# 64-head attention: exponentials in two halves, weighted sums ordered by pairs of strips

## The diff under test

The transposes announce their first four blocks and their last four apart; ScalarE takes the exponential of each half by itself; TensorE does numerators and denominators of strips 0 and 1 after the first half, then those of strips 2 and 3 after the second. The number and the shapes of the matmuls are the same.

```diff
-                        after(dve, sem("x3_pt"), rr)
+                        after(dve, sem("x3_pt"), 2 * rr)
...
-                    act.wait_ge(sem("x3_pt"), rr + 1)
                     after(act, sem("x3_pv"), rr)
-                    nc.scalar.activation(pT[:].rearrange("p n q -> p (n q)"), p_ps, ACT.Exp,
-                                         scale=float(DK3) ** -0.5).then_inc(sem("x3_p"), 1)
+                    for h in range(2):
+                        act.wait_ge(sem("x3_pt"), 2 * rr + h + 1)
+                        nc.scalar.activation(pT[:, J3 * h:J3 * (h + 1)].rearrange("p n q -> p (n q)"),
+                                             p_ps[:, h * D:(h + 1) * D], ACT.Exp,
+                                             scale=float(DK3) ** -0.5).then_inc(sem("x3_p"), 1)
...
-                    after(pe, sem("x3_p"), rr)
+                    after(pe, sem("x3_p"), 2 * rr)
                     for n in range(2 * J3):
                         mm = nc.tensor.transpose(p_ps[:, n * P:(n + 1) * P], p32[:, n * P:(n + 1) * P], ident[:, :])
-                    mm.then_inc(sem("x3_pt"), 1)
+                        if n % J3 == J3 - 1:
+                            mm.then_inc(sem("x3_pt"), 1)
...
-                    pe.wait_ge(sem("x3_p"), rr + 1)
                     after(pe, sem("o_steps"), 2 * rr)
...
-                    for b in range(BT):
-                        tok = slice(b * C, (b + 1) * C)
+                    for h in range(2):
+                        pe.wait_ge(sem("x3_p"), 2 * rr + h + 1)
+                        strips = range(h * J3 // 2, (h + 1) * J3 // 2)
+                        for b in range(BT):
+                            tok = slice(b * C, (b + 1) * C)
+                            for u in range(2):
+                                for j in strips:
+                                    nc.tensor.matmul(num[32 * j:32 * j + 32, tok],
+                                                     vz[:, par, b, RG * r + j, 16 * u:16 * u + 32],
+                                                     pT[:, 2 * j + u, tok], start=u == 0, stop=u == 1)
                         for u in range(2):
-                            for j in range(J3):
-                                nc.tensor.matmul(num[32 * j:32 * j + 32, tok], vz[:, par, b, RG * r + j, 16 * u:16 * u + 32],
-                                                 pT[:, 2 * j + u, tok], start=u == 0, stop=u == 1)
-                    for u in range(2):
-                        for j in range(J3):
-                            mm = nc.tensor.matmul(den[32 * j:32 * j + 32, :], ones[:, 16 * u:16 * u + 32], pT[:, 2 * j + u, :],
-                                                  start=u == 0, stop=u == 1)
+                            for j in strips:
+                                mm = nc.tensor.matmul(den[32 * j:32 * j + 32, :], ones[:, 16 * u:16 * u + 32],
+                                                      pT[:, 2 * j + u, :], start=u == 0, stop=u == 1)
                     mm.then_inc(sem("x3_pv"), 1)
```

## The computation

```python
qh, kh, vh = proj(q, Wq, bq), proj(k, Wk, bk), proj(v, Wv, bv)   # (b, H, s, dk, M)
qh, kh, vh = (interfere(qh), interfere(kh), interfere(vh))
scores = jnp.einsum('bhqdm,bhkdm->bhqkm', qh, kh) / math.sqrt(dk)
weights = jax.nn.softmax(scores, axis=3)
out = jnp.einsum('bhqkm,bhkdm->bhqdm', weights, vh)
return out.reshape(b, s, dm) @ Wo.T + bo
```

## Where the time went without the edit

| what | value |
|---|---|
| median of the runs | 1376.2 us |
| the profiled execution, its own time | 1378.8 us |
| its span | 1376.9 us |
| TensorE matmul (PE) busy | 1262.5 us, 92% |
| VectorE (DVE) busy | 811.2 us, 59% |
| ScalarE (ACT) busy | 487.1 us, 35% |
| mean granted TensorE clock | 0.966 |
| projections of this stage, line 1222 | run from 588.7 us to about 1040 us |
| exponential, line 1190 | 64 times, mean 1024 ns |
| transposes, line 1254 | 512 times, mean 278 ns |

### Profiler output for the unedited kernel

One profiled execution on the slowest core, in us unless ns is written; L12 is line 12 of the kernel. 1 busy time (PEld: TensorE's weight loads), 2 busy tenths in 40 slices (PEclk: granted clock), 3 DMA queues, 4 the chain that ended last, 5 costly groups with the idle time before them and its releaser, 6 DMA issues. The chain is left out here.

```text
span 1376.9 us, 25599 instructions
## 1 busy us (share of the span) xinstructions
PE 1262.5 (92%) x8840; PEld 706.6 (51%) x8840; DVE 811.2 (59%) x1650; ACT 487.1 (35%) x1092; POOL 350.5 (25%) x836
## 2 busy tenths in 40 slices
PE   8599998989987799889999999999985999999997
PEld 2144555665545655345555555555542555555554
DVE  3776664656656454347766767788775344354534
ACT  3834445983447723312222232223224111111111
POOL 0643443242442423432122223332324000000000
PEclk9699998999999999999999999999988999999999
DMA  8500001370004200080000000000000000000000
GB/s 291 190 0 0 1 0 41 121 233 0 0 8 138 70 0 0 1 322 17 10 9 8 15 8 8 15 8 8 1 32 9 1 0 31 1 31 0 31 1 32
DMA packets 31659, 58.13 MB, mean 42 GB/s; under 512 B 4432, under 2 KB 7632, under 8 KB 31504
## 3 DMA queue, kind: packets, MB, share of 16 engines
q1 hardware_dynamic: 31600, 57.35, 12.5%
HBM read 53.14 MB, written 4.19 MB: 42 GB/s over the span
## 5 line engine op out<-in xcount | busy, mean ns | idle before, releaser
L121 POOL TENSOR_TENSOR held<-ln_const 1x1 f32<-1x1 f32 x272 | 53.5, 197 | 503.3 <-ACT scratch L136 491.6
L845 PE MATMUL ps<-wide,xnT 128*128 128x512 f32 x384 | 176.0, 602 | 0.0
L1450 DVE SCALAR_TENSOR_TENSOR sg<-ps,usc,sg 128x512 f32<-128x512 f32 x56 | 42.0, 751 | 167.4 <-ACT sg L1504 167.4
L1531 PE MATMUL ps<-xT,wf 128*128 128x512 f16 x336 | 127.9, 381 | 1.4 <-DVE xT L1417 1.4
L1546 PE MATMUL ps<-down_r,hid_r 128*128 128x512 f32 x448 | 123.5, 417 | 4.2 <-DVE hid_r L1456 4.1
L1532 PE MATMUL ps<-xT,wf 128*128 128x512 f16 x336 | 127.3, 379 | 0.0
L1504 ACT ACTIVATE sg<-ps,gsc 128x512 f32<-128x512 f32 x56 | 38.7, 690 | 250.5 <-PE ps L1532 250.5
L1190 ACT ACTIVATE pT<-ps 128x1024 f32<-128x1024 f32 x64 | 65.6, 1024 | 173.0 <-PE ps L1254 173.0
L1222 PE MATMUL ps<-wf,eT 128*128 128x512 f32 x256 | 124.4, 610 | 1.4 <-DVE vz L1090 1.4
L1032 POOL TENSOR_TENSOR kx<-kT,hmask 128x512 f32<-128x512 f32 x64 | 65.9, 1041 | 170.1 <-PE ps L1246 92.5
L845 PEld LDWEIGHTS ps<-wide,xnT 128*128 128x128 f32 x384 | 70.6, 193 | 72.3 <-issue 71.6
(11 more groups left out here) (191 smaller groups left out, 2185.4 us busy)
## 6 DMA issues: line engine op xcount, KB each, us to landing
eT<-in_ctxT SPq DMA_DIRECT2D x48, 256.0 KB, 2.7
erow<-in_ctx SPq DMA_DIRECT2D x32, 256.0 KB, 2.7
x<-in_x SPq DMA_DIRECT2D x2, 2048.0 KB, 13.2
out<-x SPq DMA_DIRECT2D x16, 256.0 KB, 2.0
wide<-in_gate_t SPq DMA_DIRECT2D x1, 3584.0 KB, 12.3
wide<-in_up_t SPq DMA_DIRECT2D x1, 3584.0 KB, 20.6
wf<-in_ctx SPq DMA_DIRECT2D x3, 1024.0 KB, 7.7
wide<-in_f_base SPq DMA_DIRECT2D x3, 1024.0 KB, 10.2
```

Source lines behind the costliest of these rows:

```text
L845: nc.tensor.matmul(bk(2 + par), xnT[:, par, k, :], wbase[ph][:, k, :], start=k == 0, stop=False)
L1531: nc.tensor.matmul(bk(b), w16, xT_parts[:, 0, k, :], start=k == 0, stop=False)
```

## Expected

The prediction took TensorE to bound the attention stage, busy 98.14 of 100 us. Two strips abreast instead of four would add 64 rounds x 0.69 = 44 us to about 1376 us, giving 1420 us, range 1400 to 1428 us.

## On the chip

The edit cost 1.5% of the run time.

| | before | after |
|---|---|---|
| median of the runs | 1376.29 us (1375.97 to 1376.76, 4 runs) | 1396.51 us (1395.85 to 1398.74, 4 runs) |
| ratio | | 1.0149, 95% interval 1.0132 to 1.0167 |
| span of the profiled execution | 1376.9 us | 1396.9 us |
| its own time | 1378.8 us | 1398.7 us |

The change costs 20.2 us, 1.5%. The forecast was 1420 us, range 1400 to 1428: the direction was right, the size twice too large.

The account below looks back on a forecast made before the run.

Parts of the forecast that it names:

- TensorE sets the pace: Attention stage: TensorE is busy 98.14 of 100 us at full granted clock, so extra TensorE time adds to the end directly.
- the exponential was not waited for: Before the weighted sums: the exponential ends at 710.97 us, TensorE begins them 1.33 us later; gain about zero.
- the strips are the cost: Weighted sums: the new order offers two strips at a time instead of nearly four abreast, 1.78 us a round instead of 1.02.
- 1.72 us of work: One round's weighted sums: the time of its matmuls with two strips abreast; one after the other they would take 3.44 us.
- 0.16 us of loss: One round's weighted sums: 1.02 us before against a perfect 0.86 four abreast; the same loss assumed for the new order.
- 0.1 us where the second pair of strips overlaps the first: Mid-block: last sums of strips 0 and 1 overlap the first of strips 2 and 3, saving about 0.1 us a round.
- shaded the result to 0.69 us more: Each of 64 rounds: 0.76 us added, lowered to 0.69 because TensorE may let more of the second half start early.
- the way to be wrong (strips queued each by itself): Weighted sums: deep queues for each strip keep four strips busy, time stays about 1376 us; within 0.2%: chance 0.07.
- perhaps 1 us in the last tile: Last tile: with no projection to hide behind, the half exponentials could gain perhaps 1 us.

## Review

### Why the prediction was right in direction and twice too large

**The cause of the slowdown.** The new order takes TensorE from four 32-column strips at work together to two, in the first and in the last third of each block of weighted sums. Each block of weighted sums went from 1.022 to 1.492 us, 64 times, in a stage where TensorE is busy 98% of the time, so 30.1 us were added to its path. With the new order alone, under one whole exponential, the kernel took 1400.68 us (before, in the same runs, 1376.03) and the 52 steady rounds in the middle of the 64 took 376.23 us, exactly as with the whole change (before: 351.77). With the half exponentials alone it took 1374.88 us (ratio 1.000, 0.9985 to 1.0016).

**What was right.** That TensorE sets the pace and added TensorE time reaches the end: in the 52 rounds its busy time grew by 24.48 us and the stretch by 24.46. That the exponential was not waited for: after the change its halves end 1.78 us before the weighted sums begin. That the strips are the cost.

**What was wrong: the overlap between the halves of the block.** The prediction counted 1.72 us of work for a round with two strips abreast, added 0.16 us of loss, took off 0.1 us where the second pair of strips overlaps the first, and shaded the result to 0.69 us more in each round. Measured: 0.470 us more. The overlap is 1.72 + 0.16 - 1.49 = 0.39 us, four times what was taken off.

The trace shows why: the denominators of strips 0 and 1 and the numerators of strips 2 and 3 run beside each other. In these traces a strip's matmul starts ahead of earlier ones of other strips; it is held back only while a pass that stands before it in the program finds three passes already waiting on its own strip. The numerators of strips 0 and 1 are eight passes each with four denominator passes behind them, so strips 2 and 3 have to wait for the first denominator pass, 0.48 us; four strips are then at work until the first pair has finished, and the second pair ends alone. So the second pair does all of its work 0.48 us late, and that is the 0.47 us by which the block grew. Two kernels with other orders confirm it: with the denominators put last the second pair starts when three passes of each first strip wait (0.26 us) and the block is 1.269 us; with the strips one by one each strip starts at the denominators of the one before and the block is 1.022 + 3 x 0.470 = 2.432 us (1458.07 us in all). The prediction named this as the way to be wrong (strips queued each by itself) but gave it only as all or nothing, 1376 us; the strips do run ahead of each other, by three waiting passes.

The Trainium skill, "TensorEngine Tiling (Array Packing)", Tiling Modes, has matmuls of 128 rows and 32 columns as four tiles that work independently; the traces agree: the 48 passes of a round would take 3.44 us one after the other at a projection pass's price of 0.84 ns a column, and the kernel before does them in 1.02 us. The Trainium skill, "TensorE: Matmul & The Clock Gate", The mechanism, says that matmuls start and end strictly in program order, only weight loads being pulled ahead. The trace differs: in the block of the kernel after that starts at 715.89 us numerators of strips 2 and 3 start at 716.38 us, and denominators of strips 0 and 1, which stand before them in the program, at 716.47, 716.58 and 716.69. The measurement decides here.

**What gave back the other 10 us (30.1 added, 20.0 between the two profiles).** Beside perhaps 1 us in the last tile the prediction had no term outside the blocks, and none for the clock. With 0.470 us in place of 0.69 it would have given 1376.2 + 30.1 = 1406 us, inside the range; the measured 1396.5 us lies below it because some 10 us came back elsewhere. Nearly all of that goes with the granted clock, and little with the half exponentials. Between the two profiled executions it splits so. 3.00 us came back ahead of the first block, where the program is the same in both. 0.46 us came back in the first tile, in the one round that has no projection and where TensorE waits for VectorE's subtraction after the block anyway; with the order alone the first six rounds cost the same 41.08 us. The last five rounds took 2.46 us less although their blocks grew by 5 x 0.47 = 2.35 us (28.72 to 26.26 us), so 4.81 us came back. The stretch behind the last block's start holds one longer block (0.47 us more) and took 1.39 us less, which makes 1.86 us. The four together are 3.00 + 0.46 + 4.81 + 1.86 = 10.1 us.

In the last five rounds the prediction expected about 1 us of gain from the halves; they are worth 0.71 (with the order alone the five rounds took 26.97). The waits of TensorE in this stretch, of the kernel before and then of the kernel after (engine, line, what was waited for: us in total, times, longest):

```profile
PE ps L1254 <- DVE p L1129: 4.8, 3, 2.7
PE ps L1267 <- ACT pT L1190: 1.6, 2, 1.1
```

```profile
PE ps L1256 <- DVE p L1129: 5.1, 3, 2.8
PE ps L1272 <- ACT pT L1191: 0.4, 1, 0.4
```

The wait for the exponential fell from 1.6 to 0.4 us, which is all that the halves were there for. The rest of the 4.81 us goes with the clock: the granted clock of these rounds was 0.82 before and 1.00 after. In the profile before it was at 1.2 GHz for 10.2 us from 1011.3 us on (the last but two of the figures is the clock), and eight transposes of that stretch stood in the trace for 1.97 us, against 1.09 in the profile after:

```profile
1011.30:1021.50 10.20, 8.38 (x112) 5.58 (x116) 6.04 (x8) 2.05 (x2) 1.97 (x3) 0.50 0.01 2
```

The other two stretches follow the clock as well. By the clock's records in the traces it stood at 1.2 GHz for 64.9 us ahead of the first block before and for 58.0 after, and behind the last block's start for 17.5 and 13.4 us. Six profiles of six kernels agree: the first block starts at 607.65 and 607.75 us in the two with 51.2 us at 1.2 GHz ahead of it, at 610.11 with 58.0, and at 612.55 to 613.11 in the three with 64.9 to 68.3.

The recorded runs show the same without a profile. Within each of the six kernels a run whose mean granted clock was 0.001 higher was on average 0.8 to 1.0 us shorter (the kernel before: from 1377.71 us at 0.965 to 1371.07 at 0.972). The median clock was 0.968 in 13 runs of the kernel before, 0.973 in four with the order alone and 0.977 in the four of the kernel after. By an estimate from these slopes the 0.009 is worth some 8 us, and at one clock the whole change and the order alone both cost about 29 us, close to the 30.1 of the blocks.

Why the clock was granted more in the kernel after stays open. In the last five rounds it fell in the two profiles with the short block (the kernel before, and the one with the halves alone: 0.87) and in none of the four with a longer one, but TensorE's longest wait there was 2.7 us before and 2.8 us after, so that wait alone does not decide it. Ahead of the first block the program is the same and the time at 1.2 GHz still lay between 51.2 and 68.3 us.

### What to carry to other kernels

When small matmuls share TensorE by strips, their order is part of the cost: give the strips in turns, so that no strip gets more than a few passes ahead of another. Before splitting an operation to start its consumer earlier, look whether the consumer waits at all; here it came 1.3 us late by itself, and the split was worth about 0.7 us in the last tile (one profile of each kernel) and nothing in the 52 steady rounds. When the cost of a new order is estimated, lay out the passes strip by strip in time, rather than multiply the work by the number of strips abreast. When two kernels' times are compared to within a per cent, read the granted clock of the runs beside them: here it hid about 8 of 29 us.

### What the hardware showed that was not expected

TensorE starts matmuls out of program order between strips, with three passes waiting for each strip: three orders of the same 48 passes gave blocks of 1.269, 1.492 and 2.432 us, and each fits that limit by the start times in its trace. Where nothing holds a strip up, a numerator pass of 64 columns follows another after 56 ns (the strip's first after 80 ns) and a denominator pass of 128 columns after 109 ns, in all orders.

The same kernel's executions spread by up to 6.7 us (the kernel before, 1371.07 to 1377.72 us in 13 runs), in step with their mean granted clock (0.972 and 0.968 in these two, 0.965 in another at 1377.71 us). The stage's steady rounds, at full clock throughout, took 351.77 us in one profile of this kernel and 351.79 in one of the kernel with the halves alone, which does the same matmuls in the same order. A stretch of the trace with a constant clock told the cause to some hundredths of a microsecond where the whole time could not tell it to two.
